# Wide cross attention: the output projection with the weights stationary, in two halves, and turned back

### What is the reference?

```python
x = x + _L0_attn_ref(_layernorm(x), ...)
x = x + _L0_xattn_ref(ctx_768, _layernorm(x), ...)
x = x + _L0_ffn_ref(_layernorm(x), ...)
x = x + _L1_attn_ref(_layernorm(x), ...)
x = x + _L1_xattn_ref(_layernorm(x), ctx_768, ..., mask)     # the change acts here
x = x + _L1_ffn_ref(_layernorm(x), ...)

def _L1_xattn_ref(x, context, ln_gamma, ln_beta, Wq, Wkv, Wo, bo, mask):
    xn = (x - mu) * jax.lax.rsqrt(var + LN_EPS) * ln_gamma + ln_beta
    q = xn @ Wq                                # 256 -> 16 heads x 64
    k, v = jnp.split(context @ Wkv, 2, axis=-1)
    dots = jnp.einsum('bhnd,bhmd->bhnm', q, k) * scale
    attn = jax.nn.softmax(jnp.where(mask, dots, -jnp.inf), axis=-1)
    out = jnp.einsum('bhnm,bhmd->bhnd', attn, v)
    out = out.transpose(0, 2, 1, 3).reshape(x.shape[0], x.shape[1], INNER)
    return out @ Wo + bo                       # 1024 -> 256
```

### What was edited?

The weights become the stationary operand (128x128) and the heads of both lanes move together, 200 columns. The result comes out transposed, two chunks of 128 columns of x, and is summed over eight blocks of the inner width: blocks 0 to 3 (the first half's heads) at the end of the pair, blocks 4 to 7 in step 2 of the next pair. ScalarE copies the result to SBUF in step 3, TensorE turns it back with four transposes in step 4, VectorE adds both lanes in step 5, and the transposing of the next pair's rows moves from step 5 to step 6. The heads' buffer holds two pairs.

```diff
-                    rowsum=[S, RING, ITEM], ..., headsT=[P, LANES, WM, S],
+                    rowsum=[S, RING, ITEM], ..., headsT=[P, 2, WM, LANES, S], projT=[P, DC, LANES, S],
+        side_chunk = lambda c: side[:, c * LANES * S:(c + 1) * LANES * S]
...
-            def project(of, lane):
-                pe.wait_ge(a[lane * MH + MH - 1].headsT, of.n)
-                for m in range(WM):
-                    last = nc.tensor.matmul(side_rows(lane), t.headsT[:, lane, m, :], w.proj[:, m, :], start=(m == 0), stop=(m == WM - 1))
-                last.then_inc(proj_ready[lane], 1)
+            def project(of, hf):
+                if hf == HALVES - 1:
+                    pe.wait_ge(a[ITEMS - 1].headsT, of.n)
+                for c in range(DC):
+                    for m in range(hf * MH, (hf + 1) * MH):
+                        last = nc.tensor.matmul(side_chunk(c), w.proj[:, m, c * P:(c + 1) * P], t.headsT[:, of.buf, m, :, :].rearrange("p l s -> p (l s)"),
+                                                start=(c == 0 and m == 0), stop=(c == DC - 1 and m == WM - 1))
+                if hf == HALVES - 1:
+                    last.then_inc(s.projT_ready, 1)
+
+            def turn_proj(of):
+                pe.wait_ge(s.projT, of.done)
+                for lane in range(LANES):
+                    for c in range(DC):
+                        at = lane * D + c * P
+                        last = nc.tensor.transpose(side[0:S, at:at + P], t.projT[:, c, lane, :], g.ident[:, :])
+                last.then_inc(s.proj_ready, 1)
...
-                    if here.hf == 0 and i == 3 and before:
-                        pe.wait_ge(added[0], count(pe, here, here.pair))
-                        project(before, 1)
-                    if here.hf == 0 and i == 5 and after and not last_pair(here):
-                        if before:
-                            pe.wait_ge(added[1], count(pe, here, here.pair))
-                        turn_rows(next_pair(pe, here))
+                    if here.hf == 0 and before:
+                        if i == 2:
+                            project(before, 1)
+                        if i == 4:
+                            turn_proj(before)
                     if here.hf == 1 and i == 7:
                         project(here, 0)
+                    if here.hf == 0 and i == 6 and after and not last_pair(here):
+                        if before:
+                            pe.wait_ge(s.added, before.done)
+                        turn_rows(next_pair(pe, here))
...
+            def keep_proj(of):                                   # ScalarE, step 3
+                act.wait_ge(s.projT_ready, of.done)
+                nc.scalar.copy(t.projT[:, :, :, :].rearrange("p c l s -> p (c l s)"), side[:, 0:DC * LANES * S]).then_inc(s.projT, 1)
...
-            def add(of, lane):
-                lane, b, n = lane_of(dve, of, lane)
-                dve.wait_ge(proj_ready[lane], count(dve, of, of.pair + 1))
-                dve.wait_ge(s.biased, n)
-                nc.vector.scalar_tensor_tensor(g.x[:, b, :], side_rows(lane), t.any[:, :], g.x[:, b, :], ALU.mult, ALU.add).then_inc(added[lane], 1)
+            def add(of):
+                dve.wait_ge(s.proj_ready, of.done)
+                for lane, b, n in [lane_of(dve, of, lane) for lane in range(LANES)]:
+                    dve.wait_ge(s.biased, n)
+                    last = nc.vector.scalar_tensor_tensor(g.x[:, b, :], side_rows(lane), t.any[:, :], g.x[:, b, :], ALU.mult, ALU.add)
+                last.then_inc(s.added, 1)
...
-                    if here.hf == 0 and i == 3 and before:
-                        add(before, 1)
-                    if here.hf == 1 and i == 7:
-                        add(here, 0)
+                    if here.hf == 0 and i == 5 and before:
+                        add(before)
```

More of the change, by code:

```diff
@@ L2306, in wide_cross_phase @@
     with ExitStack() as ctx:
-        s = semaphores(nc, ctx, "wide", "bias turned_zero any_key any_inverse any y yT_ready yT biased")
+        s = semaphores(nc, ctx, "wide", "bias turned_zero any_key any_inverse any y yT_ready yT biased projT_ready projT proj_ready added")
         made, kept_act, kept_dve = ([ctx.enter_context(nc.semaphore(f"wide_{n}_{k}{i}")) for k, i in UNITS_WIDE] for n in ("made", "kept_act", "kept_dve"))
         a = [semaphores(nc, ctx, f"wide{i}", "scores_ready masked rowsum inverse probs turned_ready probsT_act probsT_dve heads_ready headsT") for i in range(ITEMS)]
-        proj_ready, added = ([ctx.enter_context(nc.semaphore(f"wide_{n}{lane}")) for lane in range(LANES)] for n in ("proj_ready", "added"))
         ctx_loaded = [ctx.enter_context(nc.semaphore(f"wide_ctx_loaded{k}")) for k in range(2)]
@@ L2313, in wide_cross_phase @@
                     v=[TMAX, HALVES, NT, LANES, BANK], qT=[P, HALVES, MH, LANES, S], bias=[S, CTX], least=[S, RING, ITEM], probs=[S, RING, ITEM, CTX],
-                    rowsum=[S, RING, ITEM], inverse=[S, RING, ITEM], probsT=[TMAX, RING, ITEM, NT * S], headsT=[P, LANES, WM, S],
+                    rowsum=[S, RING, ITEM], inverse=[S, RING, ITEM], probsT=[TMAX, RING, ITEM, NT * S], headsT=[P, 2, WM, LANES, S], projT=[P, DC, LANES, S],
                     hold_dve=[S, ITEMS], hold_pool=[S, ITEMS], any_key=[S, 1], any_inverse=[S, 1], any=[S, 1])
@@ L2326, in half_at @@
             fixed = isinstance(pair, int)
-            return Fields(hf=hf, buf=at % 2, fixed=fixed, pair=pair, n=pair * HALVES + (hf + 1) if fixed else eng.snap(pair * HALVES + (hf + 1)))
+            return Fields(hf=hf, buf=at % 2, fixed=fixed, pair=pair, done=pair + 1 if fixed else eng.snap(pair + 1), n=pair * HALVES + (hf + 1) if fixed else eng.snap(pair * HALVES + (hf + 1)))
         def count(eng, of, value):
@@ L2539, in _ @@
             by_v(LAST, ITEMS - 1)
-            pe.wait_ge(added[0], PAIRS)
             project(LAST, 1)
+            turn_proj(LAST)
         @block.scalar
@@ L2588, in run @@
                         keep_probs(before, ITEMS - 1)
-                    if here.hf == 0 and i == 5 and after and not last_pair(here):
+                    if here.hf == 0 and i == 3 and before:
+                        keep_proj(before)
+                    if here.hf == 0 and i == 6 and after and not last_pair(here):
                         keep_rows(next_pair(act, here))
@@ L2596, in _ @@
             keep_probs(LAST, ITEMS - 1)
+            keep_proj(LAST)
         @block.vector
@@ L2649, in keep_heads @@
                 dve.wait_ge(a[i].heads_ready, of.n)
-                nc.vector.tensor_copy(t.headsT[:, LANE_OF(i), of.hf * MH + BLOCK_OF(i), :], heads_bank).then_inc(a[i].headsT, 1)
-            def add(of, lane):
-                lane, b, n = lane_of(dve, of, lane)
-                dve.wait_ge(proj_ready[lane], count(dve, of, of.pair + 1))
-                dve.wait_ge(s.biased, n)
-                nc.vector.scalar_tensor_tensor(g.x[:, b, :], side_rows(lane), t.any[:, :], g.x[:, b, :], ALU.mult, ALU.add).then_inc(added[lane], 1)
+                nc.vector.tensor_copy(t.headsT[:, of.buf, of.hf * MH + BLOCK_OF(i), LANE_OF(i), :], heads_bank).then_inc(a[i].headsT, 1)
+            def add(of):
[4 more added lines that the diff above has]
+                last.then_inc(s.added, 1)
             def run(before, here, after):
@@ L2690, in _ @@
             keep_heads(LAST, ITEMS - 1)
-            add(LAST, 1)
+            add(LAST)
 GATHER = 8
```

### What does the profiler show before the change?

How to read it: one execution, slowest core, us unless ns; L and a number is a source line. 1 busy time by engine, 2 the same in 40 slices (tenths; PEclk the granted TensorE clock), 3 DMA queues, 4 the chain that set the end, 5 groups by cost and what they waited for, 6 DMA issues and landing times. The chain is left out here.

```text
span 3799.3 us, 71289 instructions
## 1 busy us (share of the span) xinstructions
PE 3555.2 (94%) x25628; PEld 2433.8 (64%) x25629; DVE 1923.6 (51%) x6166; ACT 1630.4 (43%) x3491; POOL 1561.1 (41%) x2142
## 2 busy tenths in 40 slices
PE   8997999998999778999799999999999989999997
PEld 5664555555777664444466666666666658899986
DVE  4664666664777664665454555545555446211123
ACT  4663555554666306777244444444444421111111
POOL 1001333333667515553355555555555547100025
PEclk9999999999999789999999999999999989999998
DMA  9401111100000153000100000000000001799962
GB/s 286 160 0 38 39 38 37 37 13 12 10 18 18 38 174 75 18 18 10 41 7 8 7 7 13 7 7 7 12 7 7 1 5 54 261 324 326 327 218 78
DMA packets 111418, 262.50 MB, mean 69 GB/s; under 512 B 24003, under 2 KB 70240, under 8 KB 95840
## 3 DMA queue, kind: packets, MB, share of 16 engines
q1 hardware_dynamic: 90208, 224.70, 18.3%
q0 software_dynamic: 16384, 26.29, 2.5%
q10 hardware_dynamic: 4608, 8.39, 0.6%
HBM read 196.61 MB, written 62.65 MB: 68 GB/s over the span
## 5 line engine op out<-in xcount | busy, mean ns | idle before, releaser
L2389 POOL TENSOR_SCALAR wide_probs<-wide_probs,wide_inverse 100x361 f32<-100x361 f32 x512 | 607.4, 1199 | 0.1
L2570 ACT ACTIVATE wide_probs<-wide_probs,wide_least 100x361 f32<-100x361 f32 x512 | 300.9, 589 | 627.9 <-DVE wide_least L2636 627.9
L2636 DVE CUSTOM_DVE_ANT_0 wide_probs<-banks,wide_bias 100x361 f32<-100x361 f32 x512 | 251.5, 529 | 124.7 <-issue 124.7
L2387 POOL TENSOR_TENSOR wide_hold_pool<-eps 100x1 f32<-100x1 f32 x256 | 50.9, 199 | 580.1 <-DVE wide_inverse L2642 578.7
L2445 PE MATMUL banks<-w_wide_v,wide_c 64*120 64x512 f32 (+1 forms) x1152 | 263.5, 589 | 2.5 <-DVE wide_v L2622 1.8
L2069 ACT ACTIVATE rot_h<-banks,w_rot_b 128x800 f32<-128x800 f32 x256 | 223.6, 924 | 86.4 <-PE banks L1943 82.9
L2439 PE MATMUL banks<-wide_c,w_wide_k 64*128 64x361 f32 x1536 | 255.4, 464 | 3.1 <-DVE wide_kT L2619 2.3
L2481 PEld LDWEIGHTS banks<-ident,wide_probs 100*120 100x120 f32 (+1 forms) x1536 | 158.8, 172 | 149.7 <-issue 119.3
L2467 PE MATMUL banks<-wide_kT,wide_qT 64*100 64x361 f32 x1024 | 221.7, 510 | 2.3 <-issue 2.2
L3068 ACT ACTIVATE tiles_hT<-banks 128x512 f32<-128x512 f32 x114 | 68.1, 597 | 346.3 <-PE banks L2984 346.3
L2642 DVE RECIPROCAL wide_inverse<-wide_rowsum 100x2 f32<-100x2 f32 x256 | 42.4, 166 | 341.6 <-ACT wide_probs L2570 341.6
(11 more groups left out here) (458 smaller groups left out, 7678.9 us busy)
## 6 DMA issues: line engine op xcount, KB each, us to landing
tiles_w<-in_moe_w SPq DMA_DIRECT2D x114, 1024.0 KB, 5.1
slots<-zeros SPq DMA_DIRECT2D x58, 512.0 KB, 5.6
cross_c<-in_ctxT SPq DMA_DIRECT2D x32, 270.8 KB, 4.3
wide_c<-in_ctxT SPq DMA_DIRECT2D x32, 270.8 KB, 4.1
mix_kT<-slots SPq DMA_DIRECT2D x32, 256.0 KB, 4.1
slots<-mix_kT ACTq DMA_DIRECT2D x32, 256.0 KB, 3.9
tiles_rows<-slots SPq DMA_DIRECT2D x57, 128.0 KB, 4.7
slots<-tiles_out SPq DMA_DIRECT2D x57, 128.0 KB, 4.9
```

The source lines that it names most:

```text
L2389: last = nc.gpsimd.tensor_scalar(t.probs[:, i % RING, j, :], t.probs[:, i % RING, j, :], t.inverse[:, i % RING, j:j + 1], None, ALU.mult)
L2570: last = nc.scalar.activation(t.probs[:, i % RING, j, :], t.probs[:, i % RING, j, :], ACT.Exp, bias=t.least[:, i % RING, j:j + 1], scale=-1.0,
L2636: last = nc.vector.tensor_tensor_reduce(t.probs[:, i % RING, j, :], scores(j), t.bias[:, :], -1.0, LARGEST, ALU.add, ALU.min, t.least[:, i ...
```

### How fast was the old version?

| | us |
|---|---|
| time, median of 3 runs (3780.67 to 3787.54) | 3781.61 |
| the profiled execution's own time | 3801.12 |
| its span | 3799.3 |
| TensorE (PE) busy | 3555.2 (94%) |
| VectorE (DVE) busy | 1923.6 (51%) |
| ScalarE (ACT) busy | 1630.4 (43%) |
| GpSimd (POOL) busy | 1561.1 (41%) |

### What happened to the run time?

The kernel needs nearly the same time, 0.19% less.

| | us |
|---|---|
| before, median of 16 runs (3772.28 to 3788.78) | 3781.18 |
| after, median of 16 runs (3767.29 to 3779.26) | 3775.50 |
| ratio after to before | 0.9981 (95% interval 0.9973 to 0.9990) |
| profiled execution after, its span | 3767.4 |

The kernel became faster by 0.19%, about 7 us by the ratio (4 to 10 by its interval).

A forecast was written before the change was run, and what follows sets the result against it. TensorE was taken to bound the kernel where the change acts; 7.26 - 5.62 - 0.5 = 1.1 us less a pair, 18 us in 16 pairs, with some 1.5 us more once at the end, gave 3764 us, range 3756 to 3773.

The forecast's parts named there:

- That TensorE bounds the phase: In the wide cross attention TensorE is busy 1076.97 of 1080 us at full clock, other engines 43 to 56%.
- The projection: In each pair, two lanes' projections of 7.26 us become two halves of 16 passes, 2.81 us each, 5.62 us together.
- The turn back: Four new transposes in each pair, of 128 columns in place of 100, estimated at 0.5 to 0.6 us.
- A sum of busy stretches, multiplied by 16: TensorE's time in a pair: 7.26 - 5.62 - 0.5 = 1.1 us less, 18 us in 16 pairs.
- The last pair: At its end a copy, the turn and two additions in a row cost some 1.5 us more, once.
- The way to the other side: Without the projection the chain has no slack, stalling TensorE over 1.3 us a pair: about 3785 us; slower given 0.04.

### Why was the prediction wrong in size and right in direction?

- **That TensorE bounds the phase.** Right up to the last pair. (GpSimd, put at up to 56% busy, was at 55%, 597.77 of 1080 us.) In the steady pairs each step is TensorE's own stream: steps with a key product take 4.00 us in both kernels, and nothing that the change took from VectorE or gave to ScalarE is seen there.
- **The projection: two blocks, put at 2.81 us each from the query product.** The step that was mis-sized first. They took 2.91 and 2.90 us, 5.81 a pair and not 5.62. A pass of 200 columns starts 0.169 us after the one before, as in the query product, but a block also pays at both its ends: its first pass takes 0.273 and its last 0.262 us to the next start. The query product doesn't pay the second of these, since transposes follow it and not scores. With 32 passes in one block the pair was 0.20 us shorter (77.05 against 77.25 us, from one run), as one pair of ends less should give.
- **The turn back at 0.5 us.** It cost 0.62 us. The starts within it are 0.109 us apart with 128 moving columns, 0.086 in the row transposes with 100, and it too has its ends. So the undisturbed pair fell from 78.08 to 77.25 us, 0.83 and not 1.14 us: 12.4 us over 15 pairs where 17.1 were expected. This was the larger miss, 4.7 us, against 3.7 us at the loop's turns.
- **A sum of busy stretches, multiplied by 16.** The step that failed outright: the sum had no term for the loop of TensorE. At each of its six turns the next scores come 3.7 to 4.2 us after the sequencer's branch, and the branch is taken some 16 passes ahead. Before, these 16 passes were the projection of 256 columns, 3.6 us, and hid most of it; now they are passes of 200 columns, 2.9 us, so at this place the shorter block saves next to nothing (4.15 and 4.14 us from the block's start to the scores at one turn). Turns cost 4.9 us before and 8.7 after. The changed phase took 1263.2 us before and 1253.3 after. With TensorE's loop written out, and all else as changed, the kernel took 3764.74 us and the phase 1241.7; with the kernel before written out, 3778.36 and 1257.7. Without turns the change is thus worth 16.0 us, with them 9.8. In pairs 0 to 14 alone it is 12.4 and 8.7; the rest lies in the last pair and is likely the clock's for the most part, as said below. The reverse also holds: with the block moved one step ahead of the turn the kernel took 3795.67 us, since TensorE then idled up to 2.8 us at a turn, and its granted clock fell to 0.5 behind five of the six. The Trainium skill, "Advanced Engine Details and Errata", section "Engine Queue Depths", gives TensorE a queue of 64. Here the branch stands 16 passes ahead, which with their weight loads are 32 records; section "Control Flow Timing" of the same page gives some 108 ns for a compare-and-branch. The trace has 83 ns for the record of the branch that leaves the loop, but 3.3 to 3.8 us for those that go back, so for a turn the measurement decides.
- **The last pair, put at 1.5 us more for the copy and turn in a row.** It was 1.2 us shorter (91.5 to 90.3), in the other direction; its last half waits for GpSimd, and there the granted clock was at 0.5 for 30.4 us before and for 27.0 after, which the prediction had no term for. Half of that difference would be 1.7 us, an estimate, so the run doesn't show what the copy and the turn cost.
- **The way to the other side, stalls by the chain through VectorE, ScalarE and GpSimd.** It didn't happen. Step 3, which lost its projection, takes 4.00 us. With only TensorE's loop written out, the others' loops and waits unchanged, each of pairs 1 to 14 took 77.24 or 77.25 us.
- **From the phase to the kernel.** Of the 9.8 us of the phase the ratio shows 7.2, with 3.8 to 10.2 by its interval, and the medians 5.7; the 16 runs of each kernel spread over 16.5 and 12.0 us, so the rest isn't told from scatter.

The main cause of the measured outcome: the shorter passes, less the turn back, save 0.83 us in each of 15 pairs, 12.4 us, and 3.7 us of it are given back at six turns of TensorE's loop, where the old, longer block had hidden more of the 3.7 to 4.2 us from the branch back to the next scores. The last pair adds 1.2 us, which makes the 9.8. That the branch back costs this time is shown by writing the loop out; why it does, whether for the block of instructions loaded behind it, is argued from the times alone.

### What carries over to other kernels?

When an engine is full and its work is in a loop, look at the loop's turn apart from its body: a hole marked "issue" there is hidden only by work already queued, so a faster block as the last work of the loop saves little, and a long block belongs at just that place. Cost a block from rows that are followed by the same kind of work, ends included. Measure the changed phase by itself, since another phase of the same kernel scattered here by twice the size of the effect. And read the granted clock of every stretch with holes in it before its length is put down to anything else.

### What did the runs show of the hardware?

- At a loop turn of TensorE here 3.7 to 4.2 us pass from the branch back to the first matmul, 3.3 to 3.8 of them in the record of the branch, with a 16 KB block of instructions loaded 0.9 to 1.4 us after the branch and a second one 3.1 to 3.6 us later. The branch that leaves the loop took 83 ns. Straight code of the same phase, which also loads a block about every 16 us, ran through without such holes, pairs alike within 0.02 us.
- With little queued at the turn (1.09 us) TensorE idled for 2.4 to 2.8 us, and the granted clock fell to 0.5 at five of six turns, for 3.4 to 6.8 us: passes of 200 columns then started 0.333 us apart and not 0.169. The hole and the clock cost about the same (9.3 and 9.2 us over six turns). With the block kept at the turn TensorE idled for 0.9 to 1.27 us there, and it stayed at 1.00.
- In the last half of the last pair, with TensorE waiting for GpSimd, the granted clock was at 0.5 for 21.5, 27.0, 28.2, 30.4 and 37.4 us in five kernels, whose last pairs took 87.3, 90.3, 90.9, 91.5 and 98.2 us; the sixth, with the block moved ahead of the turn, had 27.8 and 93.3.
- At a granted clock of 1.00 float32 passes start 0.216 us apart at 256 columns and 0.169 at 200, 0.84 ns a column in both, with stationary operands of 128x100 and of 128x128: the wider one shows no cost.
- A block of full-height passes at 200 columns, with 64-column ones ahead of it and 64-row ones behind, pays 0.2 us at its two ends, whatever its length (16 or 32 passes: 2.90 and 5.61 us).
